# Projections that start on the high half, and attention stacks with rows at every eighth partition, in a decoder layer on one core

### Which function is being tuned?

```python
x = x + attn(layernorm(x))         # softmax(q k^T / 4 + alibi_causal) v, then Wo, bo
x = x + xattn(layernorm(x), ctx)   # softmax(q k^T / 4) v over 120 context tokens, Wo, bo
x = x + tanh(layernorm(x) @ W0 @ W1 @ W2 + bias)
```

### What was edited?

The projections (queries, keys, values and outputs of both attentions, and the feed-forward one) get two entries in TensorE's order, next to each other: the first waits for the high half of the input and does hi·hi and hi·lo, the second waits for the low half. The query and key stacks send both copies of the high half when it is there, then the low one. The sixteen rows of a part go to partitions 0, 8, ..., 120, plus 0, 4 and 1 for the three parts; the bias rows go to 2 and 3, the row of maxima to 127, so a score contracts over 128 partitions instead of 97 and the maxima over 127 instead of 96. The cross-attention and feed-forward side gets a tile `cross_n` of its own beside `chain_n`. The layer norm subtracts the mean and multiplies in one operation, without the two that formed -mean·rstd.

```diff
-TRIPLE = (0, 16, 64)
+TRIPLE = (0, 4, 1)
+ROWSTEP = 8
-AUG = 32
-SHIFT = 96
+AUG = 2
+SHIFT = 127
...
-("FFN", -3, 0), ... ("V", 0, 0), ... ("XV", -1, 0), ... ("OUT_PROJ", -1, 0),
+("FFN", -3, 0), ("FFN", -3, 1), ... ("V", 0, 0), ("V", 0, 1), ... ("XV", -1, 0), ("XV", -1, 1), ...
...
 def restack(name, made, nat, stacks, halves):
     def f(i, b, _):
-        wait(sp, made, 1, i, b, 1)
+        wait(sp, f"{made}_hi", 1, i, b, 1)
...
-        for row, half_ in zip(TRIPLE, halves):
-            sp.dma_start(stacks[b % 2][row:row + HD, :, :].rearrange("r h t -> r (h t)").bitcast(F32),
+        for half_, row in sorted(zip(halves, TRIPLE)):
+            if half_:
+                wait(sp, f"{made}_lo", 1, i, b, 1)
+            sp.dma_start(stacks[b % 2][row:P:ROWSTEP, :, :].rearrange("r h t -> r (h t)").bitcast(F32),
                          nat[:, half_, :, :].rearrange("p a t -> p (a t)"))\
...
 def dims_out(kind, w, src_t, ready, pair=False):
-    def f(i, b, _):
+    def f(i, b, part):
+        name = ready + ("_lo" if part else "_hi")
...
-                for n, (wt, h) in enumerate(((w_hi, 0), (w_hi, 1), (w_lo, 0))):
+                for n, (wt, h) in enumerate(((w_hi, 1),) if part else ((w_hi, 0), (w_lo, 0))):
...
-"HEADS_OUT": norm_heads("HEADS_OUT", "heads_normed", lambda i, b: wait(dve, "out_ready", 1, i, b - 1)),
-"XHEADS_OUT": norm_heads("XHEADS_OUT", "xheads_normed", lambda i, b: wait(dve, "LN2_T_pe", 1, i, b + 2)),
+"HEADS_OUT": norm_heads("HEADS_OUT", "heads_normed", chain_n, lambda i, b: wait(dve, "LN2_T_pe", 1, i, b)),
+"XHEADS_OUT": norm_heads("XHEADS_OUT", "xheads_normed", cross_n, lambda i, b: wait(dve, "out_ready", 1, i, b)),
...
-        pool.tensor_tensor(mr[:, :].unsqueeze(2), mv[:, :, 0:1], rstd[:, :].unsqueeze(2), ALU.mult)\
...
-        pool.tensor_scalar(nmr[:, :], mr[:, :], -1.0, 0.0, ALU.mult, ALU.add).then_inc(sem(s), 1)
...
-            last = pool.tensor_scalar(dst[:, a, :], src[b % 2][:, a, :], rstd[:, a:a + 1],
-                                      nmr[:, a:a + 1], ALU.mult, ALU.add)
+            last = pool.tensor_scalar(dst[:, a, :], src[b % 2][:, a, :], mv[:, a, 0:1],
+                                      rstd[:, a:a + 1], ALU.subtract, ALU.mult)
```

More of the change, by code:

```diff
@@ L68 @@
         ("LN3_T", -3, 0), ("XMAX", -2, 3), ("ATTEND", -1, 2), ("SCORE", -1, 14), ("XMAX", -2, 4),
[L69 to L72, removed]
+        ("SCORE", -1, 15), ("XMAX", -2, 5), ("FFN", -3, 0), ("FFN", -3, 1), ("ATTEND", -1, 3), ("XMAX", -2, 6),
+        ("V", 0, 0), ("V", 0, 1), ("XMAX", -2, 7), ("HEADS_OUT", -1, 0), ("HEADS_OUT", -1, 1), ("MAX", 0, 0),
+        ("XMAX_T", -2, 0), ("MAX", 0, 1), ("OUT_T", -1, 0), ("MAX", 0, 2), ("XV", -1, 0), ("XV", -1, 1),
+        ("MAX", 0, 3), ("MAX", 0, 4), ("MAX", 0, 5), ("OUT_PROJ", -1, 0), ("OUT_PROJ", -1, 1), ("XSCORE", -2, 0),
         ("XSCORE", -2, 1), ("MAX", 0, 6), ("MAX", 0, 7), ("XSCORE", -2, 2), ("MAX", 0, 8),
@@ L75 @@
         ("XATTEND", -2, 1), ("MAX", 0, 10), ("XSCORE", -2, 6), ("MAX", 0, 11), ("XSCORE", -2, 7),
-        ("LN2_T", -1, 0), ("MAX_T", 0, 0), ("XATTEND", -2, 2), ("XATTEND", -2, 3), ("XQ", -1, 0),
+        ("LN2_T", -1, 0), ("MAX_T", 0, 0), ("XATTEND", -2, 2), ("XATTEND", -2, 3), ("XQ", -1, 0), ("XQ", -1, 1),
         ("SCORE", 0, 0), ("SCORE", 0, 1), ("XHEADS_OUT", -2, 0), ("SCORE", 0, 2),
         ("XHEADS_OUT", -2, 1), ("SCORE", 0, 3), ("LN1_T", 1, 0), ("SCORE", 0, 4), ("XOUT_T", -2, 0),
-        ("ATTEND", 0, 0), ("SCORE", 0, 5), ("K", 1, 0), ("SCORE", 0, 6), ("XOUT_PROJ", -2, 0),
-        ("SCORE", 0, 7), ("SCORE", 0, 8), ("CTX_T", 0, 0), ("Q", 1, 0), ("SCORE", 0, 9),
-        ("XMAX", -1, 0), ("SCORE", 0, 10), ("XMAX", -1, 1), ("XK", 0, 0), ("XMAX", -1, 2),
+        ("ATTEND", 0, 0), ("SCORE", 0, 5), ("K", 1, 0), ("K", 1, 1), ("SCORE", 0, 6), ("XOUT_PROJ", -2, 0), ("XOUT_PROJ", -2, 1),
+        ("SCORE", 0, 7), ("SCORE", 0, 8), ("CTX_T", 0, 0), ("Q", 1, 0), ("Q", 1, 1), ("SCORE", 0, 9),
+        ("XMAX", -1, 0), ("SCORE", 0, 10), ("XMAX", -1, 1), ("XK", 0, 0), ("XK", 0, 1), ("XMAX", -1, 2),
     ),
@@ L130 @@
     FILLS[_k] = ("misc", 1)
+HALVED = ("ATTEND", "XATTEND", "Q", "K", "V", "XQ", "XK", "XV", "OUT_PROJ", "XOUT_PROJ", "FFN")
 FIRST_STEP, LOOP_FROM, LOOP_TO, END_STEP = -2, 6, 62, NSEQ + 3
@@ L144, in bank_turns @@
                 continue
-            if kind in ("ATTEND", "XATTEND"):
+            if kind in HALVED:
                 if part % 2:
@@ L197, in build @@
         chain_n = sb("chain_n", [P, NB, D])
+        cross_n = sb("cross_n", [P, NB, D])
         x_in = [sb(f"x_in{p}", [P, NB, D]) for p in range(2)]
@@ L211, in build @@
         ln_sb = {n: (sb(f"st_{n}", [P, NB, 6]), sb(f"mv_{n}", [P, NB, 2]), sb(f"ve_{n}", [P, NB]),
-                     sb(f"rstd_{n}", [P, NB]), sb(f"mr_{n}", [P, NB]), sb(f"nmr_{n}", [P, NB]))
+                     sb(f"rstd_{n}", [P, NB]))
                  for n in ("LN1", "LN2", "LN3")}
@@ L358, in _ @@
             sp.wait_ge(sem("alibi_copied"), 1)
-            sp.dma_start(k_stack[1][AUG:AUG + 2, :, :].bitcast(F32), k_stack[0][AUG:AUG + 2, :, :].bitcast(F32))\
-                .then_inc(sem("rows_set"), 16)
+            for p in range(2):
+                sp.dma_start(k_stack[p][AUG:AUG + 2, :, :].bitcast(F32), k_stack[0][0:2, :, :].bitcast(F32))\
+                    .then_inc(sem("rows_set"), 16)
+            sp.wait_ge(sem("rows_set"), 16 * 7)
             def load_x(i, b, _):
@@ L382, in restack_xk @@
                 for row, half_ in zip(TRIPLE, (0, 1, 0)):
-                    sp.dma_start(xk_stack[row:row + HD, b % 2, :, :].rearrange("r h t -> r (h t)").bitcast(F32),
+                    sp.dma_start(xk_stack[row:P:ROWSTEP, b % 2, :, :].rearrange("r h t -> r (h t)").bitcast(F32),
                                  scr_xk[half_, b % 2]).then_inc(sem("xk_stacked"), 16)
@@ L415, in _ @@
                 "XK_SAVE": save_xk, "XK_STACK": restack_xk,
-                "Q_STACK": restack("q", "Q_lo", q_nat, q_stack, (0, 0, 1)),
-                "K_STACK": restack("k", "K_lo", k_nat, k_stack, (0, 1, 0)),
-                "XQ_STACK": restack("xq", "XQ_lo", q_nat, [xq_stack] * 2, (0, 0, 1)),
+                "Q_STACK": restack("q", "Q", q_nat, q_stack, (0, 0, 1)),
+                "K_STACK": restack("k", "K", k_nat, k_stack, (0, 1, 0)),
+                "XQ_STACK": restack("xq", "XQ", q_nat, [xq_stack] * 2, (0, 0, 1)),
                 "MAX_STACK": stack_max("s", lambda b: q_stack[b % 2]),
@@ L463, in dims_out @@
             def dims_out(kind, w, src_t, ready, pair=False):
-                def f(i, b, _):
+                def f(i, b, part):
+                    name = ready + ("_lo" if part else "_hi")
                     if pair:
-                        wait_pair(pe, ready, 1, i, b // 2 + 1)
+                        wait_pair(pe, name, 1, i, b // 2 + 1)
                     else:
-                        wait(pe, ready, 1, i, b, 1)
-                    bk = blocks(take_bank(pe, kind, i, b))
+                        wait(pe, name, 1, i, b, 1)
+                    bk = blocks(bank_of(kind, i, b) if part else take_bank(pe, kind, i, b))
@@ L471, in f @@
                     for m in range(NB):
                         for k in range(NB):
-                            for n, (wt, h) in enumerate(((w_hi, 0), (w_hi, 1), (w_lo, 0))):
+                            for n, (wt, h) in enumerate(((w_hi, 1),) if part else ((w_hi, 0), (w_lo, 0))):
                                 mm = pe.matmul(bk[:, m, :], wt[w][:, k, m * P:(m + 1) * P],
-                                               src_t(h, k), start=(k == 0 and n == 0),
-                                               stop=(k == NB - 1 and n == 2))
@@ L477, in f @@
-                    mm.then_inc(sem(f"{kind}_pe"), 1)
+                                               src_t(h, k), start=(part + m + k + n == 0),
+                                               stop=(part + m + k == 3), skip_group_check=True)
+                    if part:
+                        mm.then_inc(sem(f"{kind}_pe"), 1)
                 return f
             def tokens_out(kind, w, src_t, ready):
-                def f(i, b, _):
-                    wait(pe, ready, 1, i, b, 1)
-                    bk = blocks(take_bank(pe, kind, i, b))
+                def f(i, b, part):
+                    wait(pe, ready + ("_lo" if part else "_hi"), 1, i, b, 1)
+                    bk = blocks(bank_of(kind, i, b) if part else take_bank(pe, kind, i, b))
@@ L485, in f @@
                     for m in range(NB):
                         for k in range(NB):
-                            for n, (h, wt) in enumerate(((0, w_hi), (0, w_lo), (1, w_hi))):
+                            for n, (h, wt) in enumerate(((1, w_hi),) if part else ((0, w_hi), (0, w_lo))):
                                 mm = pe.matmul(bk[:, m, :], src_t(h, k)[:, m * P:(m + 1) * P],
-                                               wt[w][:, k, :], start=(k == 0 and n == 0),
-                                               stop=(k == NB - 1 and n == 2))
```

(71 more changed lines are left out.)

### What did one profiled run look like?

How to read it: one execution, slowest core, us unless ns; L and a number is a source line. 1 busy time by engine, 2 the same in 40 slices (tenths; PEclk the granted TensorE clock), 3 DMA queues, 4 the chain that set the end, 5 groups by cost and what they waited for, 6 DMA issues and landing times.

```text
span 2790.1 us, 70718 instructions
## 1 busy us (share of the span) xinstructions
PE 2495.2 (89%) x23737; PEld 2048.2 (73%) x23864; DVE 1714.9 (61%) x3714; ACT 1403.3 (50%) x3067; POOL 714.5 (26%) x1359
## 2 busy tenths in 40 slices
PE   3789999999999999999999999999999999999985
PEld 2577777777777777777777777777777777777774
DVE  3365666665666666666666566666666666656652
ACT  2245555555555545555555555555455555455542
POOL 2112222222222222222222222222222222222221
PEclk8799999999999999999999999999999999999996
DMA  3466556566556556556656655655665665665541
GB/s 74 63 89 90 88 88 96 84 90 93 82 85 96 91 83 96 84 87 96 90 83 93 92 87 87 96 89 85 96 88 81 93 95 85 92 87 87 90 76 21
DMA packets 162889, 240.65 MB, mean 86 GB/s; under 512 B 21790, under 2 KB 86030, under 8 KB 159766
## 3 DMA queue, kind: packets, MB, share of 16 engines
q1 hardware_dynamic: 161304, 239.99, 57.2%
q10 hardware_dynamic: 1536, 0.01, 0.0%
HBM read 53.12 MB, written 33.55 MB: 31 GB/s over the span
## 4 chain that ended last, share of the span: by engine, by line
PE 57%; DMA 24%; DVE 6%; SPq 4%; issue 4%; ACT 4%; ACTq 1%; POOL 0%; DVEq 0%; POOLq 0%
DMA q_stack<-q_nat 12%; PE ps_misc L474 10%; DMA ctx_in<-in_ctx 9%; PE ps_misc L488 9%; PE ps_max L540 4%; SPq L394 4%; PE ps_score L585 3%; PE ps_score L572 3%; PE ps_max L553 3%; PE ps_attend L600 3%; PE ps_max L530 3%; PE ps_score L574 3%; PE ps_score L576 3%; PE ps_misc L630 2%; PE ps_max L536 2%
## 5 line engine op out<-in xcount | busy, mean ns | idle before, releaser
L901 DVE TENSOR_REDUCE neg_max_s<-ps_max 128x2 f32<-128x512 f32 (+1 forms) x768 | 483.1, 682 | 111.3 <-PE ps_max L530 73.0
L750 ACT ACTIVATE probs<-ps_score 128x384 f32<-128x384 f32 x1024 | 470.0, 492 | 141.3 <-PE ps_score L576 135.4
L757 ACT ACTIVATE xprobs<-ps_score 120x512 f32<-120x512 f32 x512 | 295.5, 599 | 244.4 <-PE ps_score L585 237.1
L1018 POOL TENSOR_SCALAR ve_LN<-mv_LN 128x2 f32<-128x2 f32 x192 | 36.8, 191 | 1342.7 <-DVE mv_LN L923 1342.7
L574 PE MATMUL ps_score<-q_stack,k_stack 97*128 97x256 f32 x1024 | 378.1, 369 | 0.0
L909 DVE TENSOR_REDUCE neg_max_x<-ps_max 128x4 f32<-128x480 f32 x512 | 314.2, 651 | 70.3 <-PE ps_max L553 70.3
L572 PE MATMUL ps_score<-mask_k,ident_b 128*128 128x256 bf16 x1024 | 290.9, 284 | 22.6 <-DMA q_stack<-neg_max_t_s 15.0
L576 PE MATMUL ps_score<-q_stack,k_stack 97*128 97x256 f32 x1024 | 291.1, 284 | 0.0
L1044 POOL TENSOR_TENSOR res<-res,chain_n 128x512 f32<-128x512 f32 x64 | 82.4, 1288 | 605.2 <-ACT chain_n L795 605.2
L585 PE MATMUL ps_score<-xq_stack,xk_stack 97*120 97x256 f32 x1024 | 227.2, 314 | 3.5 <-DMA xq_stack<-neg_max_t_x 2.8
L574 PEld LDWEIGHTS ps_score<-q_stack,k_stack 97*128 97x128 f32 x1024 | 206.6, 202 | 1.5
(11 more groups left out here) (153 smaller groups left out, 6026.9 us busy)
## 6 DMA issues: line engine op xcount, KB each, us to landing
k_stack<-k_nat SPq DMA_DIRECT2D x192, 256.0 KB, 6.9
q_stack<-q_nat SPq DMA_DIRECT2D x192, 256.0 KB, 7.2
xq_stack<-q_nat SPq DMA_DIRECT2D x192, 256.0 KB, 6.0
xk_stack<-scr_xk SPq DMA_DIRECT2D x192, 128.0 KB, 3.7
x_in<-in_x SPq DMA_DIRECT2D x64, 256.0 KB, 3.2
scr_xk<-k_nat SPq DMA_DIRECT2D x32, 512.0 KB, 6.8
out_y<-res SPq DMA_DIRECT2D x64, 256.0 KB, 2.2
ctx_in<-in_ctx SPq DMA_DIRECT2D x32, 240.0 KB, 7.9
```

What stands on the lines that cost most here:

```text
L750: act.activation(probs[:, h % 8, :], bank_of("SCORE", i, b, h)[:, P:4 * P], ACT.Exp)\
L757: act.activation(xprobs[0:C, at:at + 2, :], blocks(bank_of("XSCORE", i, b, u))[0:C], ACT.Exp).then_inc(sem("xprobs_ready"), 1)
L901: dve.tensor_reduce(o, ins, AX.X, ALU.max, negate=True).then_inc(sem("max_taken"), 1)
```

### How fast was the old version?

| | before |
|---|---|
| time, median of 3 | 2786.0 us |
| the profiled execution's own time | 2791.88 us |
| its span | 2790.1 us |
| mean granted TensorE clock | 0.954 |
| TensorE matmul busy | 2495.2 us (89%) |
| VectorE / ScalarE / GpSimd busy | 1714.9 / 1403.3 / 714.5 us |
| transfers moved | 240.65 MB, mean 86 GB/s |

### What was predicted before the run?

TensorE, busy 2495 of 2790 us, was taken to bound the kernel; 90 + 63 + 53 = 206 us saved, with 30 us taken back, gave about 2610 us, range 2555 to 2690 us.

### Faster or slower?

Change in run time: -6.1%.

The kernel takes 2616.5 us (median of four runs, 2616.1 to 2617.9) where the kernel before, run beside it, took 2785.1: a ratio of 0.939 with a 95% interval of 0.9372 to 0.9408.

The account below looks back on a forecast made before the run.

Parts of the forecast that it names:

- The main cause: Stack writes to sixteen neighbouring partitions, at 109 to 126 GB/s; rows at every eighth expected to give some 200 GB/s.
- both rests of TensorE: TensorE's waits for the context load and query stack, 2.9 and 2.0 us each; loads landing 2.5 to 5 us sooner cover them.
- The sum: If all goes, 90 us of context-load waits, 63 of query-stack waits and 53 of clock make 206 us.
- The two waits: TensorE's waits for the context load (90.3 us, 31 times) and, in the loop, the query stack (62.7 us).
- The clock: After the rest before the context transposes it falls from 1.00 to 0.83 for ten us: 53 us lost over 31 pairs.
- The layer norm: Two normalisation operations fewer on GpSimd, 0.2 us or so each, shorten chains that TensorE hardly waits for.
- The early start on the high half: Starting the work with the high half was to give some 0.5 us more, beside stacks landing sooner.
- 30 us were taken back: Allowance of 30 us against the 206 us, for waits that show once the transfer and clock losses are gone.
- The strongest way to a slower kernel: Scattered rows write at 95 GB/s, key and query stacks take 16 us instead of 12.5; about 2950 us; slower 0.04.

### Why was the prediction right?

**The main cause, named rightly: writing sixteen neighbouring partitions was slow.** The prediction held that the stack transfers were limited at their destination and that other rows would take away both rests of TensorE. With the row layout alone the kernel before went from 2786.5 to 2558.2 us, and a 256 KB query piece landed after 3.6 us instead of 7.2; with everything but the layout it took 2746.0. The rate of a stack rose from slices of about 118 GB/s to a slice of 277. With rows at every second partition, spanning 31 of them, a piece lands as soon (3.8 us) and the kernel takes 2619.4 us, so a piece need not cover the whole memory. What it is about sixteen neighbours that is slow stays open: a piece reaches four groups of four partitions at sixteen neighbours, eight at every second and sixteen at every eighth, and it lands after 7.2, 3.8 and 3.7 us, so the rate does not simply grow with the groups; and no run spread the rows with some of them still side by side.

**The sum: 206 us expected from transfers and clock, 228 measured for the layout alone.** The two waits were read at 90 + 63 = 153 us, and they went completely. The clock was put at 53 us, from one window in which it averaged 0.83 behind the context wait. Measured, TensorE's busy time fell by 75 us with the same matmuls. The term was right for what it covered: in the loop before (300 to 2700 us), TensorE was busy for 105.6 us at a granted clock of 0.50 behind rests for the context load, and half of that is 53 us; that half the work is lost at 0.50 is an estimate from the clock. It left out 23.5 us at that level behind rests for the query stack, worth 12 us, and the start and end of the kernel, where 71 us at that level became 42, worth 14; that makes 79, beside the 75 measured. The profiled executions differ by 234 us, 159 of rest (the 153, and 6 of the first wait for the query stack) and 75 of busy time; the medians differ by 228.

**The layer norm: wrong in sign.** The prediction said that two operations less shorten chains that TensorE hardly waits for. The chains became 0.7 us longer, because the new pair subtract-then-multiply takes 1222 ns on GpSimd for 128x256 where multiply-then-add takes 555, twice in each layer norm; with multiply-then-add on the very operands of the new pass it took 561 ns, and the kernel 2547.2 us. TensorE does wait for these chains, 77 us in all (74 with the old rows): with the layer norm of before put back these waits fall to 24 us and the kernel from 2616.5 to 2550.0. The diff replaced an instruction with two operations by another with two operations; the step that failed was to take their durations as equal without a row for the new one.

**The early start on the high half: small beside the new rows, as forecast.** With the new order kept but every projection and stack waiting for the low half, the kernel takes 2632.2 us, so the early start is worth 15.7 us. The tile for the cross side was not tried by itself. With the layer norm of before, the early start, the order and that tile together are worth 8 us (2550.0 against 2558.2 with the layout alone; the runs go from 2546.4 to 2553.7 and from 2557.6 to 2562.4). The 0.5 us that the prediction gave it for each rest can't be read with the new rows, where the rests are gone. With the old rows and all the rest of the change, rests of 2.9 us for the context load became 1.5 us and the kernel 40 us faster, in spite of the slow pair; which part did that was not tried.

**Why the total came so near.** 30 us were taken back for waits that would show once the large ones were gone. The waits that showed were GpSimd's, and cost 66 us, for a reason the prediction did not have; the larger gain of the layout and the few microseconds of the rest made up for it: -228 + 66 - 8 = -170, which restates the runs one part after another, and 169 to 170 us were measured where 176 were forecast. The time was 6.5 us from the forecast, and that close by luck.

**The strongest way to a slower kernel**, scattered rows that write more slowly, did not come: a slice of a stack rose to 277 GB/s. Nor did the longer contraction cost anything: at a granted clock of 1.00 in the loop the first score matmul takes 364 ns over 128 partitions and over 97 (everything after but the old rows), the second 280 and 281.

### What carries over to other kernels?

When a transfer's destination is a few neighbouring partitions and its rate stays at one plateau whatever else runs, compare it with a transfer of the same queue that goes elsewhere (118 and 235 GB/s here), and try the rows further apart (a piece landed after 3.7 us instead of 7.2) before touching its place in the queue; a matmul over 128 partitions cost no more here than one over 97 (the first score matmul 364 ns over either). Take a fused operation's time from a row with the same pair of operations: fewer instructions with a slower pair (1222 ns instead of 555) lengthened the chain. A change in several parts that gains as forecast can still hold a part that loses; each part needs a run of its own.

### What did the runs show of the hardware?

- On GpSimd, a two-operation pass over 128x256 in float32 with two per-partition scalars took 555 to 561 ns as multiply-then-add and 1222 ns as subtract-then-multiply, on the same operands.
- Pieces of 256 KB written to sixteen partitions at every eighth or every second place ran at up to 277 or 256 GB/s within a slice, against 109 to 126 GB/s at sixteen neighbours.
- The granted clock in the loop rose from 0.97 to 1.00 when rests of 2 to 3 us went. TensorE's busy time fell by 75 us beside 153 us of rests; about 65 of the 75 lie in the loop, an estimate from the 129 us that TensorE was busy there at a granted clock of 0.50.
- As much rest in shorter pieces went with the higher clock: TensorE rested 177 of 2400 us at a granted clock of 0.97 in the kernel before (55 rests of 2 to 3 us), and 180 of 2390 us at 1.00 with everything changed but the rows (the longest rest 1.5 us).
